# A recurrent kernel whose GpSimd sums lose their waits on VectorE

### What is the reference?

```python
def cell(h, x):                       # GRU, weights 256 x 768
    r = sigmoid(i_r + h_r); z = sigmoid(i_z + h_z)
    n = tanh(i_n + r * h_n)
    return (1.0 - z) * n + z * h
x = x + gru(cond, x)                  # this is the drive below

def _derivative(q, p, drive, coupling, bias):
    dq = q - q ** 3 / 3.0 - p + drive + jnp.tanh(q) @ coupling.T + bias
    dp = EPSILON * (q + ALPHA - BETA * p)
# one step: dq1..dq4 at q, q+DT/2*dq1, q+DT/2*dq2, q+DT*dq3
q_next = clip(q + DT / 6 * (dq1 + 2 * dq2 + 2 * dq3 + dq4))
p_next = clip(p + DT / 6 * (dp1 + 2 * dp2 + 2 * dp3 + dp4))
out = x + q_trace
```

### What does the change do?

The four waits on `t2_ready` (the split of each stage) in GpSimd's `body` go. A wait for `drive_ready` comes in ahead of the two `base_d` sums, which read `drive`.

```diff
--- before.py
+++ after.py
@@ -223,6 +223,7 @@
 
             def base_with_drive(s, i):
 
+                pool.wait_ge(drive_ready, i)
                 pool.wait_ge(sp0_ready[s], i)
                 pool.tensor_tensor(base_d[s][:, :], sp0[s][:, :], drive[:, :], ALU.add).then_inc(base_d_ready[s], 1)
 
@@ -248,21 +249,15 @@
                 first = i == 1
                 if i == LATE:
                     state_rest(i - 1)
-
                 if not first:
-                    pool.wait_ge(t2_ready[0], i)
                     base_with_drive(2, i)
                     base_with_drive(3, i)
                     base_with_q0(2, i)
-
-                    pool.wait_ge(t2_ready[1], i)
                     if not (i == LATE or last):
                         kept_share(i)
                     base_with_q0(3, i)
                     if i == LATE:
                         half_outputs(0)
-
-                    pool.wait_ge(t2_ready[2], i)
                     if i == LATE:
                         kept_share(i)
                     elif not (last_gru or last):
@@ -271,8 +266,6 @@
                     pool.tensor_tensor(outb[:, at(i - 2)], outb[:, at(i - 2)], hist_q[:, at(i - 2)], ALU.add).then_inc(out_ready, 1)
                 if last:
                     return
-
-                pool.wait_ge(t2_ready[3], i)
                 if first:
                     kept_share(i)
                 elif i == LATE:
```

### What does the profiler show before the change?

The page is one execution under the profiler, slowest core; times in us unless marked ns, Lnnn a source line. Parts: engine busy times, 40 slices in busy tenths (PEclk is TensorE's granted clock), DMA queues, the critical chain, the costliest instruction groups (busy, mean ns, idle before and its releaser), DMA issues.

```text
span 163.0 us, 10691 instructions
## 1 busy us (share of the span) xinstructions
PE 135.2 (83%) x4098; PEld 123.6 (76%) x4098; DVE 151.6 (93%) x944; ACT 113.5 (70%) x635; POOL 82.7 (51%) x262
## 2 busy tenths in 40 slices
PE   0168698999898999999989998998899999998642
PEld 0158688888888888888888888887888888898431
DVE  0799899999999999999999999999999999999973
ACT  3794677677776767677776867676777767676650
POOL 5042465655555555655556454555455555555440
PEclk9999959755955865675595576598585567559555
DMA  4940000000000000000010000000000000000000
GB/s 147 414 172 4 8 4 20 6 6 20 4 22 6 16 4 20 6 6 20 6 22 4 16 4 22 4 6 20 8 20 4 18 4 20 6 6 20 4 18 16
DMA packets 5570, 4.70 MB, mean 29 GB/s; under 512 B 4496, under 2 KB 4752, under 8 KB 5520
## 3 DMA queue, kind: packets, MB, share of 16 engines
q1 hardware_dynamic: 5376, 3.87, 7.5%
q10 hardware_dynamic: 144, 0.16, 0.3%
HBM read 2.98 MB, written 1.05 MB: 25 GB/s over the span
## 4 chain that ended last, share of the span: by engine, by line
PE 48%; DVE 24%; ACT 18%; issue 6%; DMA 3%; DVEq 0%
PE ps_c_first L295 21%; ACT t L471 10%; PE ps_c_other L295 10%; DVE ps_q_odd L623 7%; PE ps_i L295 5%; DVE ps_q_even L623 5%; ACT sp L461 5%; PE ps_z L295 5%; PE ps_r L295 4%; DVE p L815 3%; DMA small<-small_dram 3%; DVE cub L623 3%; ACT sq L474 2%; DVE whh L623 1%; DVE wih L623 1%
## 5 line engine op out<-in xcount | busy, mean ns | idle before, releaser
L295 PE MATMUL ps_c_first<-t,cp 128*128 128x32 bf16 (+1 forms) x768 | 34.6, 187 | 12.2 <-ACT t L471 9.8
L295 PEld LDWEIGHTS ps_c_first<-t,cp 128*128 128x128 f16 x768 | 28.0, 103 | 18.2 <-ACT t L471 14.6
L295 PE MATMUL ps_c_other<-t,cp 128*128 128x32 bf16 (+1 forms) x768 | 34.6, 187 | 4.3 <-ACT t L471 2.6
L295 PEld LDWEIGHTS ps_c_other<-t,cp 128*128 128x128 f16 x768 | 28.0, 103 | 9.3 <-ACT t L471 5.6
L627 DVE TENSOR_TENSOR t<-t 128x64 f16<-128x64 f32 x128 | 29.0, 227 | 2.3 <-ACT t L471 0.9
L227 POOL TENSOR_TENSOR base_d<-sp,drive 128x64 f32<-128x64 f32 x62 | 18.6, 322 | 22.1 <-DVE t L627 22.1
L471 ACT ACTIVATE t<-ps_q_odd 128x64 f32<-128x64 f32 x64 | 14.3, 224 | 15.6 <-DVE ps_q_odd L623 13.7
L461 ACT ACTIVATE sp<-p 128x64 f32<-128x64 f32 x64 | 15.7, 247 | 10.1 <-DVE p L815 10.0
L295 PE MATMUL ps_r<-xhl,wih 128*128 128x32 f16 x384 | 15.2, 183 | 8.1 <-DVE wih L623 8.1
L295 PE MATMUL ps_r<-h,whh 128*128 128x32 f16 x384 | 20.5, 186 | 0.5 <-DVE whh L623 0.3
L232 POOL TENSOR_TENSOR base_q<-sq,base_d 128x64 f32<-128x64 f32 x62 | 20.0, 322 | 1.6 <-ACT sq L461 0.9
(11 more groups left out here) (102 smaller groups left out, 405.9 us busy)
## 6 DMA issues: line engine op xcount, KB each, us to landing
out_dram<-outb SPq DMA_DIRECT2D x15, 64.0 KB, 1.6
x<-x_dram SPq DMA_DIRECT2D x1, 896.0 KB, 7.1
wih<-wih_dram SPq DMA_DIRECT2D x2, 384.0 KB, 4.2
whh<-whh_dram SPq DMA_DIRECT2D x2, 384.0 KB, 5.3
coup<-coup_dram SPq DMA_DIRECT2D x1, 256.0 KB, 5.9
small<-small_dram ACTq DMA_DIRECT2D x1, 161.0 KB, 4.1
x<-x_dram SPq DMA_DIRECT2D x1, 64.0 KB, 5.4
out_dram<-outb SPq DMA_DIRECT2D x2, 32.0 KB, 1.5
```

The costliest lines, as they stand in the source:

```text
L295: return pe.matmul(ps[:, half * B : (half + 1) * B], w[:, k, tile * P : (tile + 1) * P], mov, start=start, stop=True, skip_group_check=True)
```

### How long did it take before?

| what | before |
|---|---|
| device time, median of 3 runs (lowest, highest) | 165.25 us (164.99, 165.28) |
| profiled execution: its time, its span | 164.72 us, 163.0 us |
| busy: PE, PE weight load, DVE, ACT, POOL | 83%, 76%, 93%, 70%, 51% |
| chain that ended last: PE, DVE, ACT, issue | 48%, 24%, 18%, 6% |
| granted TensorE clock, mean | 0.688 of full |
| line 627, split, DVE, x128 | 227 ns mean; shortest, median, longest 211, 226, 329 ns |
| line 627 gave POOL its start at base_d (31 times) | POOL had idled 22.1 us in all |
| the same at h2 (22), zh (30), outb of line 245 (15), xhl (13) | 13.2, 9.1, 7.5, 6.5 us |
| DVE nzb<-z,n, x32 | shortest, median, longest 215, 300, 310 ns |
| one matmul ps_c_first<-t,cp, mean | 187 ns |

### Did it help?

Run time went up by 3.6%.

The change made the kernel slower: 171.11 us (170.81 to 171.19, 4 runs) against 165.12 us (164.82 to 165.28, 4 runs), a ratio of 1.0362 with a 95% interval of 1.034 to 1.0383, or 6.0 us. The profiled execution of after took 171.18 us with a span of 169.5 us, the one of before 164.72 us with 163.0 us. The mean granted TensorE clock was 0.695 of full after and 0.688 before, so a lower clock is not the cause.

A forecast was written before the change was run, and what follows sets the result against it. The prediction took a chain through every engine as the bound (PE 48%, DVE 24%, ACT 18%, GpSimd none). Two longer splits a step over 29 steps, 4.0 us, plus 0.5, less about 1, make 3.5 us: 168.6 us, range 165.3 to 171.4.

The forecast's parts named there:

- GpSimd's earlier start is worth nothing: GpSimd has no part in the chain of waits, so starting its sums earlier shortens nothing by itself.
- The cause of a long split is both engines reading SBUF: A VectorE split beside a GpSimd sum takes about 0.10 us more, as both read SBUF at once.
- The long sum falls on the split of stage 3, at 0.07 us: Long sum would start near 81.8, under the split starting at 81.95; 0.10 us more split costs about 0.07 us.
- The base_d sums fall on the split of stage 0, at 0.07 us: First base_d sum would start near 82.95, under the split of 83.08; 0.10 us more split costs about 0.07 us.
- The split of stage 2 stays alone: The third split of a step meets no GpSimd sum, since ScalarE's h comes no earlier than it.
- The split of stage 1, beside `zh`, adds up to 0.5 us: The product zh may touch the second split of a step, adding up to 0.5 us.
- A freed `nzb` gives back 1 us: nzb, at a median of 0.30 us beside zh, shortest 0.22 us, is freed and gives back about 1 us.
- the 0.48 us: GpSimd's long sum of 82.25 idled 0.48 us for the split; without the wait it would start near 81.8.
- the margin: TensorE's eight products not needing the split are issued until 83.34, the split ends at 83.31: 0.03 us to spare.

### Why was the prediction right on the direction and short on the size?

Names used here: the split is the VectorE operation of each stage that TensorE's last four products need; `drive` is a VectorE sum ahead of the split of stage 3 in VectorE's queue; the long sum is GpSimd's 128x128 sum at the end of a step; `zh` and `nzb` are the two products, on GpSimd and on VectorE, that make the new GRU state; q1, q2, q3 and qraw are the points that VectorE writes in a step.

**What was forecast.** 168.6 us, 165.3 to 171.4, slower with 0.86, because GpSimd's sums would come to lie under VectorE's splits. Measured were 171.11 us, against 165.12 before: near the upper end, and the main cause is of that kind, but the operation that pays most, `drive`, was not foreseen. What the waits did was not to pass data; they kept GpSimd's reads of SBUF away from VectorE operations that read two SBUF tiles and that the next point depends on.

**GpSimd's earlier start is worth nothing.** Right. VectorE never idled for GpSimd in either kernel, and GpSimd is in neither chain.

**The cause of a long split is both engines reading SBUF.** Right, and now shown. With all four waits out, `drive` took 0.47 to 0.52 us beside GpSimd's 128x128 sum, in 25 of the 28 steps after 24 us (before: 0.22); with one operand of it taken from PSUM, beside the same sum, it took 0.21 us. The Trainium skill, SBUF — State Buffer, section Who interferes with whom, says the same: a VectorE instruction with two SBUF inputs and a GpSimd instruction that reads SBUF exclude each other, and whichever issued first keeps the ports for its whole length. This case agrees where GpSimd came first: the held one ends about 0.08 us after the other one ends. Where VectorE came first, the runs show less than its whole length: beside an operation of 0.22 us GpSimd's sum grew by 0.02 to 0.07 us.

**The long sum falls on the split of stage 3, at 0.07 us.** This is the term that was mis-sized, and the largest part of the miss. What is held first is `drive`, the operation ahead of the split; I looked only at what overlaps the split and not at what stands before it in VectorE's queue. The start of the sum was off as well: it was to come 0.48 us earlier and came 0.60 us earlier. Before, VectorE's q3 point, `drive` and split stood at

```profile
81.42 0.23 DVE L623 SCALAR_TENSOR_TENSOR ps_q_odd<-ps_c_first,cub 128x64 f32<-128x64 f32 x1
...
81.70 0.21 DVE L623 SCALAR_TENSOR_TENSOR drive<-hist_h,xbw 128x64 f32<-128x64 f32 x1
...
81.95 0.23 DVE L627 TENSOR_TENSOR t<-t 128x64 f16<-128x64 f32 x1
```

with the sum at 82.25, 0.83 us behind the q3 point; after, it starts 0.23 us behind it, just ahead of `drive`. About 0.07 us of that is GpSimd's `h2`, which stands ahead of the sum in its queue and starts that much earlier without the wait on the split of stage 2. With only the wait ahead of the long sum out, the sum starts 0.30 us behind the q3 point, just after `drive`, and holds the split. No run took out exactly these two waits. `drive` goes from 0.22 to 0.50 us, the split behind it starts up to 0.22 us after the tanh instead of 0.03, and the stretch from the q3 point to the end of the step costs 0.130 us. That is 3.8 us in 29 steps; with the fourth wait, the one ahead of the long sum, put back alone the kernel took 167.13 us, 4.0 us less than with all four out, and the stretch was back at 1.135 us. This is the main cause of the measured outcome. Even with `drive` unhindered the sum costs: with the fourth wait alone taken out it caught the split itself (0.33 us) and the kernel took 168.03 us against 164.82.

**The base_d sums fall on the split of stage 0, at 0.07 us.** Right in kind: the split went from 0.23 to 0.31 us. The stretch from qraw to q1 grew by 0.086 us, so there is no margin for a late split: all of the 0.08 us goes through. I had estimated 0.03 us of margin from the length of the product group, but there was none before either: in the kernel before, the ninth of the twelve products starts 0.06 us after the split's end in every group, and about 0.05 us or more behind the eighth, which follows the seventh by 0.03 us, so TensorE already waited for the split. It makes 2.5 us; with the fourth wait back alone this part remains, and the kernel is 2.1 us above before.

**The split of stage 2 stays alone.** Right: it took a median of 0.23 us in both kernels.

**The split of stage 1, beside `zh`, adds up to 0.5 us.** It added next to nothing in the changed kernel, because `zh` ends as the split begins. That this is luck is shown by the first wait, the one ahead of the base_d sums: put back alone it shifts `zh` into the split, which then takes 0.41 us, and the kernel took 174.47 us.

**A freed `nzb` gives back 1 us.** `nzb` did fall, from a median of 300 to 215 ns. The stretch from q1 to q2 gained only 0.018 us a step, 0.5 us in all (0.025 us with every step counted). `nzb` hides most of its 0.08 us: the point behind it waits for TensorE's products as well.

**The sum.** Forecast 4.0 + 0.5 - 1.0 = 3.5 us (on the 165.25 us of the table that gives 168.75; the 168.6 is 0.15 us low). Measured, by stretches: 0.130 x 29 = 3.8, 0.086 x 29 = 2.5, -0.5 and 0.3 from q2 to q3, together 6.0 us. The time came out within the range although the 0.48 us and the margin were wrong and `drive` was missing, which is in part luck: the forecast had two costs of 0.07 us a step, and there were two, of 0.130 and 0.086 us.

### What carries over to other kernels?

A wait that no data needs can be a fence in time: before you take it out, list which operations of the other engine read two SBUF tiles in the window that the freed work moves into, and look at the one ahead of the critical one in the queue too. Taking such waits out, or putting them back, is not additive, since each moves all later work of that engine; judge the set, not the single wait. If a wait cannot be had, taking one operand from PSUM can free a VectorE operation from the contest: here, for `drive`, it brought the kernel with all four waits out from 171.11 to 168.23 us.

### What was not expected of the hardware?

Which of the two is held flips within 0.04 us. `drive` 0.04 us behind the long sum took 0.50 us; 0.04 us ahead of it, 0.22 us. With the first and the fourth wait put back, where `zh` and the split of stage 1 start together, 0.02 us decided: the split was held when it led by 0.01 us or less, or not at all, and in 8 of the 9 steps where it led by 0.015 us or more it was free and `zh` took up to 0.39 us instead of 0.32. In one step of the kernel after, `drive` came first by 0.01 us and was not held, and the sum grew, from 0.46 to 0.53 us. First GpSimd's line of that step in the timeline of the kernel after, then VectorE's:

```profile
103.84 0.53 POOL L246 TENSOR_TENSOR outb<-x,hist_h 128x128 f32<-128x128 f32 x1
```

```profile
103.83 0.22 DVE L616 SCALAR_TENSOR_TENSOR drive<-hist_h,xbw 128x64 f32<-128x64 f32 x1
104.08 0.36 DVE L620 TENSOR_TENSOR t<-t 128x64 f16<-128x64 f32 x1
```

The step gains little by it, for the split behind `drive` is then the one that is held, 0.36 us. And a kernel can be slower with one fence than with none: 174.47 us with the first wait alone, 171.11 us with none, 165.1 us with all four.
